# Causal attention in a decoder layer: a head's exponentials in three operations, one for each PSUM bank

### What is the reference?

```python
scores = jnp.einsum('bhqd,bhkd->bhqk', qf, kf) * scale
causal = jnp.triu(jnp.ones((S, S), dtype=bool), k=1)
scores = jnp.where(causal, -jnp.inf, scores)
weights = jax.nn.softmax(scores, axis=-1)
out = jnp.einsum('bhqk,bhkd->bhqd', weights, v)
```

### What was edited?

The scores of a head are computed in the order 0, 1, 3, 2, so that the banks are finished one after another. Two new semaphores mark the first two banks, one in each direction. Each bank has an exponential of its own (512, 512 and 256 columns), which waits for the products in that bank, and the next head's products wait for the exponential of the bank that they write.

```diff
--- before.py
+++ after.py
@@ -45,6 +45,8 @@
 SNM = 64.0
 
 G = 4
+ST_ORDER = (0, 1, 3, 2)
+ST_PART = ((0, 512), (512, 1024), (1024, 1280))
 TRI = sum((i + 1) * P for i in range(TT))
 
 OFF = {4: 0, 3: 512, 1: 896, 2: 1024}
@@ -422,6 +424,8 @@
         nm_ready = sem("nm_ready")
         st_ready = sem("st_ready")
         exp_done = sem("exp_done")
+        st_part = sem("st_part")
+        exp_part = sem("exp_part")
         p_hi = sem("p_hi")
         p_lo_pool = sem("p_lo_pool")
         p_lo_dve = sem("p_lo_dve")
@@ -733,7 +737,7 @@
         @block.gpsimd
         def _(pool):
 
-            for s in [max_done, st_ready, exp_done, p_lo_pool, p_lo_dve, roped, cat_lo, nm_ready, v_moved[0], v_moved[1], comb_done, res_read,
+            for s in [max_done, st_ready, exp_done, exp_part, p_lo_pool, p_lo_dve, roped, cat_lo, nm_ready, v_moved[0], v_moved[1], comb_done, res_read,
                       att_ready, x2_kept] + \
                     [d[k] for d in (a_ready, a_drained) for k in A_PER] + [d[k] for d in (b_ready, b_drained) for k in B_BANK] + \
                     [b_low[k] for k in COPIED]:
@@ -1011,13 +1015,18 @@
                             pe.wait_ge(own_rows, 2 + 16 * (H // G - 1))
                         if i % G == 0:
                             pe.wait_ge(a_drained["mT"], a_upto(own, ("mT", i // G)))
-                        pe.wait_ge(exp_done, own * H + (i + FREE))
-                        for t in range(TT):
+                        for t in ST_ORDER:
+                            if t < 2:
+                                pe.wait_ge(exp_part, own * (2 * H) + (2 * i - 1 + t + FREE))
+                            if t == 2:
+                                pe.wait_ge(exp_done, own * H + (i + FREE))
                             w = S - t * P
                             o = OFF[TT - t]
                             nc.tensor.matmul(st_ps[:, o:o + w], kcT[0:K3 + G, i, t * P:(t + 1) * P],
                                              qcT[0:K3 + G, i, t * P:S], start=True, stop=False)
                             mm = nc.tensor.matmul(st_ps[:, o:o + P], identb[:, :], mask_kq[:, :], start=False, stop=True)
+                            if t in (0, 3):
+                                mm.then_inc(st_part, 1)
                         mm.then_inc(st_ready, 1)
                     elif k == "pv":
 
@@ -1270,14 +1279,18 @@
                         scaled(dst, rows[:, i % 4].unsqueeze(2).to_broadcast([P, H, 2, HD]), 1.0).then_inc(cat_hi, 1)
                     elif k == "exp":
                         g = own * H + i
-                        act.wait_ge(st_ready, g + (1 + FREE))
                         of, before = (own, i - 2) if i >= 2 else (own - 1, i + H - 2)
                         if before in HALVED:
                             wait_low(act, of, before)
                         else:
                             act.wait_ge(a_ready["pv"], a_upto(of, ("pv", before)))
-                        nc.scalar.activation(pf[:, i % 2, :], st_ps[:, 0:TRI], ACT.Exp,
-                                             scale=1.0 / (SQ * SQ * math.sqrt(HD))).then_inc(exp_done, 1)
+                        for part, (c0, c1) in enumerate(ST_PART):
+                            if part < 2:
+                                act.wait_ge(st_part, own * (2 * H) + (2 * i + part + 1))
+                            else:
+                                act.wait_ge(st_ready, g + (1 + FREE))
+                            nc.scalar.activation(pf[:, i % 2, c0:c1], st_ps[:, c0:c1], ACT.Exp, scale=1.0 / (SQ * SQ * math.sqrt(HD)))\
+                                .then_inc(exp_part if part < 2 else exp_done, 1)
                     elif k == "hi":
                         g = own * H + i
                         act.wait_ge(exp_done, g + (1 + FREE))
```

### What does the profiler show before the change?

How to read it: one execution, slowest core, us unless ns; L and a number is a source line. 1 busy time by engine, 2 the same in 40 slices (tenths; PEclk the granted TensorE clock), 3 DMA queues, 4 the chain that set the end, 5 groups by cost and what they waited for, 6 DMA issues and landing times.

```text
span 1631.9 us, 27939 instructions
## 1 busy us (share of the span) xinstructions
PE 1467.7 (90%) x10440; PEld 900.5 (55%) x10440; DVE 1186.2 (73%) x2030; ACT 900.4 (55%) x1452; POOL 767.6 (47%) x693
## 2 busy tenths in 40 slices
PE   6898888988789898587999999999999999999984
PEld 3466666666544454243665666566656665666554
DVE  4677786878459999967776677666766676667657
ACT  4367585766444553555455556555655565556542
POOL 5355362712212323888374447444744564456422
PEclk9899998988599999788999999999999999999997
DMA  9500010003011110120010001000100011000002
GB/s 288 213 27 2 28 53 28 27 28 104 27 52 52 52 52 1 64 66 13 27 40 26 27 27 38 28 27 27 39 27 27 27 32 34 27 27 29 11 1 103
DMA packets 68170, 74.69 MB, mean 46 GB/s; under 512 B 9020, under 2 KB 46524, under 8 KB 67016
## 3 DMA queue, kind: packets, MB, share of 16 engines
q1 hardware_dynamic: 67464, 68.73, 13.1%
q10 hardware_dynamic: 576, 4.19, 0.7%
HBM read 49.66 MB, written 10.49 MB: 37 GB/s over the span
## 4 chain that ended last, share of the span: by engine, by line
PE 66%; DVE 12%; issue 8%; POOL 6%; ACT 4%; DVEq 0%; ACTq 0%; POOLq 0%
PE banks L1185 48%; PE banks L920 6%; PE banks L1034 2%; PE banks L1018 2%; DVE nmf L1574 2%; PE banks L979 2%; PE banks L996 2%; POOL xsum L824 1%; ACT pf L1279 1%; POOL xsum L821 1%; DVE top L1706 1%; DVE wk L1702 1%; PE banks L1020 1%; DVE attf L1713 1%; POOL xc L829 1%
## 5 line engine op out<-in xcount | busy, mean ns | idle before, releaser
L1185 PE MATMUL banks<-xc,w 128*128 128x512 f16 x2688 | 588.8, 381 | 15.7 <-ACT banks L1228 15.7
L1185 PEld LDWEIGHTS banks<-xc,w 128*128 128x128 f16 x2688 | 263.7, 98 | 335.3 <-ACT banks L1228 21.1
L1185 PE MATMUL banks<-wd,mid 128*128 128x256 f16 x2688 | 296.6, 273 | 4.8 <-ACT banks L1228 2.8
L1185 PEld LDWEIGHTS banks<-wd,mid 128*128 128x128 f16 x2688 | 262.8, 98 | 39.3 <-ACT banks L1228 3.1
L897 POOL TENSOR_TENSOR mid<-m,mid 128x512 f16<-128x512 f32 x64 | 74.8, 1168 | 315.2 <-ACT mid L1228 315.2
L1228 ACT ACTIVATE banks<-banks 128x512 f32<-128x512 f32 x192 | 108.3, 578 | 186.5 <-PE banks L1185 186.5
L897 POOL TENSOR_TENSOR mid<-msum,mid 128x512 f16<-128x512 f32 x128 | 185.6, 1469 | 1.3 <-ACT mid L1228 1.3
L1519 DVE SCALAR_TENSOR_TENSOR w<-stage,w 128x512 f16<-128x512 f32 (+1 forms) x56 | 62.1, 1148 | 104.6 <-ACT w L1228 104.6
L1228 ACT ACTIVATE mid<-msum 128x512 f16<-128x512 f32 x128 | 81.0, 633 | 85.5 <-DVE msum L1889 29.2
L795 POOL TENSOR_TENSOR plo<-pf,phi 128x1280 f16<-128x1280 f32 x24 | 63.9, 2667 | 115.8 <-ACT phi L1228 115.6
L1574 DVE TENSOR_REDUCE nmf<-banks 128x1 f32<-128x512 f32 (+3 forms) x256 | 107.3, 481 | 10.3 <-PE banks L998 9.9
(11 more groups left out here) (255 smaller groups left out, 2961.5 us busy)
## 6 DMA issues: line engine op xcount, KB each, us to landing
stage<-w_fold SPq DMA_DIRECT2D x24, 256.0 KB, 3.0
stage<-in_Wg SPq DMA_DIRECT2D x24, 256.0 KB, 3.3
stage<-in_Wu SPq DMA_DIRECT2D x24, 256.0 KB, 3.2
stage<-in_Wd SPq DMA_DIRECT2D x24, 256.0 KB, 2.9
vcat<-vnext SPq DMA_DIRECT2D x8, 528.0 KB, 3.4
x_in<-in_x SPq DMA_DIRECT2D x4, 1024.0 KB, 6.5
x_res<-in_x SPq DMA_DIRECT2D x4, 1024.0 KB, 5.6
c_raw<-in_ctx SPq DMA_DIRECT2D x4, 1024.0 KB, 5.6
```

The costliest lines, as they stand in the source:

```text
L1185: mm = nc.tensor.matmul(out, l(x, i), r(y, i), start=start and i == 0 and j == 0, stop=stop and i == k - 1 and j == 2, skip_group_check=True)
```

### What were the times without the change?

| what | value |
|---|---|
| time, median of 3 runs | 1636.22 us (1627.93 to 1636.93) |
| time of the profiled execution | 1633.74 us |
| span of the profiled execution | 1631.9 us |
| exponentials, first and last start | 88.6 and 426.5 us |
| TensorE busy, 88 to 430 us | 295.6 of 342 us |
| VectorE busy, 88 to 430 us | 255.3 us |
| ScalarE busy, 88 to 430 us | 234.5 us |
| GpSimd busy, 88 to 430 us | 145.9 us |
| TensorE busy, 130 to 214 and 214 to 300 us | 74.2 of 84 and 75.5 of 86 us |
| VectorE busy, same stretches | 65.0 and 66.8 us |

### What was predicted before the run?

Self-attention was taken as bound by TensorE, 88% busy and waiting most for the exponential. Shorter waits (-7.7), earlier exponentials (-3.6) and added operations (+4.3) gave about -7 us: 1629 us against 1636.2, range 1619 to 1641.

### What happened to the run time?

Run time stayed within half a per cent, down by 0.23%.

The changed kernel took 1629.81 us, the median of 20 runs, against 1633.82 us for the kernel before, 20 runs beside it. The ratio is 0.9977, with a 95% interval of 0.9966 to 0.9988: 3.8 us faster (2.0 to 5.6). The profiled execution took 1628.24 us, its span 1626.4 us, 5.5 us under the span before. One execution of the kernel before can lie anywhere from 1628 to 1642 us (a single one of 4082 us is left out of the ratio), so two traces differ by more than the change does, and a stretch of a trace counts only where several kernels show it alike.

What follows compares the result with a forecast made beforehand.

Steps and rivals of the forecast that it cites:

- -7.7 - 3.6 + 4.3: Self-attention stage: us saved by shorter TensorE waits and by earlier exponentials, plus us for added ScalarE operations; about -7 us.
- Twelve waits, each shorter by 0.64 us, 7.7 us: TensorE's waits for the exponential in self-attention: first score bank free after 0.60 us instead of 1.24, saving 7.7 us.
- The exponentials start earlier, another 3.6 us: ScalarE starts after the first score product, not the fourth, some 0.7 us sooner; 0.3 us booked for each of twelve.
- The added operations, 0.34 us a head, 22 us of ScalarE, a fifth on the chain, 4.3 us: Two more ScalarE operations per head over 64 heads, 22 us, of which 13 of 64 lies on the chain: 4.3 us.
- The 0.17 us fixed part: Fixed time of a ScalarE operation, from 1.24 us for the exponential and 0.28 us for a copy of 132 columns.
- VectorE's row maxima could take part of the gain: In self-attention, part of TensorE's gain may run into VectorE's unchanged row maxima, busy 77 to 80%; no size in us.
- The other side, 1647 us by ScalarE's queue: If ScalarE's later in-order copies set the pace, half of the added 22 us shows, nothing won back; no chance of its own.

### Why was the prediction right, and where its steps missed?

The direction came out, and the time too: 1629 us was forecast, 1629.8 us measured. That the two are so close is partly luck. The forecast took 7 us off a median of three executions, 1636.2 us; over twenty executions the kernel before took 1633.8 us, and the gain was 3.8 us (2.0 to 5.6; ratio 0.9977, 0.9966 to 0.9988), about half of the 7. The sum behind it, -7.7 - 3.6 + 4.3, was right in one term, right by luck in another, wrong in the third, and left one mechanism out.

The main cause of the gain is that TensorE gets a score bank back after the first of three exponentials. With three operations, but with TensorE waiting for all of them and ScalarE for all four products, the kernel took 1.0034 of the time before (1.0018 to 1.0050); with the release of each bank alone put in, 0.9966 (0.9946 to 0.9986), 11 us less and as fast as the whole change within the intervals. TensorE's waits for the exponential fell from 11.7 us in the kernel before (15.0 with three operations and whole waits) to 6.0 there and to 5.3 in the change.

- *Twelve waits, each shorter by 0.64 us, 7.7 us.* Right in kind and nearly in size: the first operation took 0.60 us, as computed, the total of the waits fell by 6.4 us, and the waits of 1.39 us that stood behind whole-head value products in f32 became 0.69 us.
- *What these waits are worth.* The sum took a microsecond of wait as a microsecond of time. In the traces it was not one to one. Ahead of head 7's value products in the last sequence the waits for the exponential fell by 4.4 us (7.5 to 3.1) and the time by 2.2. From there to the end of the stage they fell by 1.9 us (4.2 to 2.3), new waits for GpSimd's low halves took back 1.8, and yet the time fell from 35.67 to 30.66 us, because TensorE's busy time for the same work fell by 4.4 us. That is its clock. Before, the granted clock fell to 0.50, which is 1.2 GHz, in a wait of 1.39 us and stayed there, and twenty value products that had taken 2.37 us took 4.4. After the change it fell as well, but was back ahead of the same twenty, which took 2.37 us, and at 0.50 again for the last 13 us of the stage. What brings it back was not isolated: with the early start alone the first wait was still 1.45 us, and the twenty took 2.37 us too. This mechanism stood nowhere in the prediction. That the clock is worth time is shown by filling TensorE's waits in the last sequence with unread products and changing nothing else: that brought the stretch to 29.99 us and the kernel to 0.9982 (0.9965 to 0.9999). The Trainium skill, in "TensorE: Matmul & The Clock Gate", section "What's actually happening", says that a gate passes all or half of the clock pulses by how busy TensorE has lately been. The traces here agree with that rule: 0.50 after the long waits, 1.00 up to head 11's value products once the same waits are filled.
- *The exponentials start earlier, another 3.6 us.* This failed as an addition. The early start alone is worth much against whole waits (0.9980 with it, 1.0034 without), but beside the release it shows nothing (0.9977 with both, 0.9966 with the release alone). Both shorten the same round trip between two heads, so their gains must not be added: with the release alone ScalarE's exponentials waited 25.6 us for TensorE instead of 39.4, though each still waited for all four products. In the change it was 21.0 us, but ScalarE's output copies behind the exponentials waited 25.7 us against 17.4, for TensorE's value products.
- *The added operations, 0.34 us a head, 22 us of ScalarE, a fifth on the chain, 4.3 us.* The total is near what was measured, 4.9 us (1.0034 with three operations and whole waits, 1.0004 with the order alone; by the intervals anything from 1.5 to 8.3 us), but by two errors that cancel. Their ScalarE time is a third of what was booked: busy time rose from 900.4 to 907.9 us, 0.12 us a head, because consecutive operations overlap. Three of them, with a mean duration of 0.533 us each, last 1.36 us together. The 0.17 us fixed part was read from durations; the start of the next copy showed only 0.10 us for both. Against those 7.5 us the measured cost is not a fifth but, by the middle value, nearly two thirds: with whole waits TensorE's waits for the exponential rose from 11.8 to 15.0 us. The Trainium skill, in "Perfetto Trace Analysis", section "Optimizing Scalar/DVE Operations", gives about 51 ns of fixed busy time for a ScalarE operation on PSUM and says that the profiled duration holds about twice that. By that figure an estimate for 128 operations is 6.5 us, and the trace is near it with 7.5. How much of the 4.9 us is left once the banks are released early was not isolated.
- *VectorE's row maxima could take part of the gain.* No sign of it: TensorE's waits for them ahead of head 7's value products in the last sequence were 3.9 us before and 3.7 after. Two readings behind this were a little high and enter no term. TensorE was busy 86% of the stage (295.6 of 342 us), and 88% only in its two middle stretches; VectorE was busy 77 and 78% in these and 75% of the stage.
- *The other side, 1647 us by ScalarE's queue.* It did not come. Its nearest case, three operations without any early release, took 1639.2 us.

What stays open is how many of the 3.8 us are clock. In the profiled executions the last stretch gains 5.0 us, the work ahead of it 2.2 and the work behind it -1.7. The last two can't be told from chance: kernels that are the same up to head 7's value products (before, waits filled) reached them at 400.0 and 398.7 us, and the one with only the order changed at 402.4. Nor do the traces stand for the average clock. The mean granted clock of the profiled executions is 0.940 before and 0.945 after; over the timed ones it is 0.9424 and 0.9430. By an estimate from these the change took 2 us (give or take 5) out of 188 at the half clock, each worth at most half a microsecond. So on average the clock explains about 1 us of the 3.8, at most about 3.5, and the shorter waits the rest. With the release of each bank alone the mean was 0.946, and with the filled waits 0.948, some 13 and 17 us less at the half clock, so there the clock can carry more of the gain. The intervals of the change, of the filling and of both together overlap, and the times themselves don't tell the shares apart.

### What carries over to other kernels?

Where two engines hand a buffer back and forth, release it in the pieces in which it is read: here that was worth 11 us against the same three operations released as a whole. A microsecond of wait is not a microsecond of time. Look at what the engine waits for next, and, where it is TensorE, at the granted clock behind each wait. Then check over many executions that the clock of one trace is the usual one; here it was not. Releasing early and starting early shorten the same round trip, so book one of them, not both. Cost a split operation by the start of the next instruction behind it, not by durations, and ask who stands at the end of the last piece.

### What did the runs show of the hardware?

In the last sequence, TensorE's waits for the exponential of 4.2 us over a stretch of 35.7 us (five, the longest 1.4 us, beside one of 3.3 us for VectorE that the changed kernel has too) went with a granted clock of 0.54. With them at 2.3 us, and 1.8 us of new waits for GpSimd, the clock was 0.73, and TensorE was busy 4.4 us less with the same products. Three kernels with whole waits on both sides show 0.54 to 0.56 over that stretch, the one with the early start alone 0.60 (waits of 2.9 us), and both kernels with the bank's release, alone or with all of the change, 0.73. Products that compute nothing, put into such waits, held the clock at 1.00 over 12.5 us and made the kernel faster, by 0.18% with an interval that just leaves out zero; in the changed kernel the same products did not hold it behind 420 us, where it was 0.50. A split of one exponential of 1280 columns into 512, 512 and 256 costs ScalarE 0.12 us in all, first start to last end, not two further fixed parts of 0.17 us.
